# A mixture-of-experts stage with its output loads moved between the slot loads

## The chip, the cores and the metric

The kernel runs on one core of one Trainium2 chip. The time is the device time of one execution in microseconds (us), as a median over runs. The profile comes from one more execution of the same program.

## The reference, cut to what matters

A layer on x of 4 batches x 512 tokens x 256 channels: gated self and cross attention, then a gated feed-forward part in which each token goes to the best two of 8 experts.

```
x = x + tanh(g_xattn) * attention(layernorm(x), ctx)
t = layernorm(x)                            # 2048 tokens
logits = t @ router_w.T                     # 8 experts
vals, idx = top_k(logits, 2); gate = softmax(vals)
y_e = gelu(t @ w1[e]) @ w2[e]               # only for the two chosen e
x = x + tanh(g_ffn) * (gate_0 * y_idx0 + gate_1 * y_idx1)
```

## The kernel before, in words

The attention runs batch by batch up to about 475 us. While a batch's attention runs, the routing of the batch before it is worked out, and GpSimd scatters each normalised token row, twice, into `xs_dram` by an indirect DMA, so that the rows of one expert lie together in tiles of 128. Each row has its 256 channels as a high and a low half in fp16, and one more word: the number of the row of `ys_dram` where its output belongs. Rows of `xs_dram` that hold no token have a filler there, written at the start from `xn2`.

From about 476 us the expert stage works through 39 slots (`SLOTS`), one tile of 128 rows each. The first 17 (`FULL`) are tiles that are full already with the tokens of batches 0 to 2, so they need nothing of batch 3, whose last attention and routing steps (turning y, projection, norm, logits, `best_two`, `choose`, ranks, destinations, row scatters) are put between the slots 0 to 11. Slots 17 to 38 are planned last, in `rest_list`, and need all row scatters.

One slot s passes over the engines like this:
- the sync engine (SP) reads the tile's number into a register and loads the rows (`load_slot`, L626) into one of 4 buffers; it waits until slot s-4 was turned and its target was taken;
- TensorE turns the rows (L1711), forms the up product (L1722, 24 matmuls) and the down product (L1732, 12 matmuls). In its order the turn is two slots ahead and the up product one slot ahead of the down product;
- ACT copies the turned rows, applies gelu twice (L917 in f32, L918 in fp16) and copies the output out of PSUM (L924);
- VectorE copies the expert's weights into a buffer (`weights`, two slots ahead, L1340; the expert's number comes from a register load, L1336), forms the low half of the hidden tile (`hidden_low`, L1354) and works out the target rows of the outputs (`targets`, one slot ahead, L1346 and L1349);
- GpSimd scatters the outputs to `ys_dram` (L796). `stored(s)` is the wait for the landing of slot s's scatter.

Each engine runs its instructions in the order in which the code issues them; no scheduler moves them. Between them stand semaphores. All of the sync engine's DMAs go out on one hardware queue, GpSimd's indirect ones on a software queue.

At the end each token's two outputs are loaded back and added. For batches 0 to 2, whose outputs are complete once slot 30 (`OLD_END` - 1) is stored, `outputs_back(b)` loads 2 x 512 KB, and `sums(i)` adds them with two VectorE instructions for each of 12 tiles of 128 tokens (L1357). `SUMS_BEHIND` says how many sums stand behind which slot; the others follow slot 38. For batch 3, four loads of 256 KB (L664) wait until slot 38 is stored; then come eight last VectorE instructions and the two last stores. `weigh(1)` (four small VectorE instructions) makes the gates of batch 3. `result(b)` stores a batch.

## Time and profile before

| | |
|---|---|
| median of 3 runs | 623.89 us (623.29 to 623.95) |
| the profiled execution | 623.06 us, of which its span is 621.2 us |
| TensorE matmuls busy | 555.3 us, 89% |
| VectorE busy | 505.7 us, 81% |
| ACT busy | 368.9 us, 59% |
| GpSimd busy | 212.3 us, 34% |

A share of busy time is an average over stages with different limits: the attention, the expert slots and the end. The time line begins with the first instruction; the span ends with the last one. What is in brackets at a row's end is how long its engine stood idle before it, and what ended that. PE is TensorE, PEld its weight load, DVE is VectorE, POOL is GpSimd, SPq and DVEq are the sequencers of the sync engine and of VectorE.

### The profile page before, as it was taken

To read this page: it belongs to the slowest core of one execution; us is meant where nothing else is said; L and a number is where in the kernel's file an instruction comes from. 1 tells how busy PE (TensorE), PEld (TensorE's weight loads), DVE (VectorE), ACT (ScalarE), POOL (GpSimd) and SP (SyncE) were. 2 spreads that over 40 slices of the span, in tenths; PEclk is the share of its full clock that TensorE was granted. 3 is DMA by queue.
4 is the path that set the end of the run, shared out by engine and by line. 5 is a ranking of instruction groups with operands and counts; after the bars stand their busy time and mean duration, and the time that the engine had idled before them with its cause. 6 is when DMAs were issued, how large, how long until landed. Compare 5 with 4: busy or idle time off the path is not lost.

```text
span 621.2 us, 13857 instructions
## 1 busy us (share of the span) xinstructions
PE 555.3 (89%) x5236; PEld 291.2 (47%) x5236; DVE 505.7 (81%) x1159; ACT 368.9 (59%) x540; POOL 212.3 (34%) x281
## 2 busy tenths in 40 slices
PE   3999978899999899999899999999888978999980
PEld 2555333333233343343433333433324977899980
DVE  4676798899998899989898998787834798777877
ACT  4545515655665566567557657567578654566651
POOL 5200002133123232752241652252661366733330
PEclk9999999999999999999999999999999998999996
DMA  7879898199963142143131231131024223332376
GB/s 161 277 237 363 301 263 205 44 279 285 255 202 103 35 136 88 50 137 100 39 137 35 93 130 55 66 103 35 26 69 144 87 63 101 105 97 87 102 256 220
DMA packets 71761, 86.47 MB, mean 139 GB/s; under 512 B 8368, under 2 KB 63280, under 8 KB 71696
## 3 DMA queue, kind: packets, MB, share of 16 engines
q1 hardware_dynamic: 68288, 76.27, 41.0%
q0 software_dynamic: 3408, 9.33, 4.4%
q8 instruction: 42, 0.69, 0.5%
q14 instruction: 23, 0.19, 0.1%
HBM read 43.03 MB, written 42.55 MB: 138 GB/s over the span
## 4 chain that ended last, share of the span: by engine, by line
PE 57%; DVE 26%; issue 5%; POOL 5%; ACT 4%; DMA 2%; DVEq 0%; SPq 0%; POOLq 0%; ACTq 0%
PE bank L1636 11%; DVE negmax L1024 10%; PE bank L1722 6%; PE bank L1732 5%; PE bank L1532 5%; PE bank L1537 4%; PE bank L1679 4%; PE bank L1511 4%; PE bank L1682 4%; PE bank L1545 3%; PE bank L1518 2%; PE bank L1593 2%; POOL xs_dram L785 2%; ACT probs_mem L883 2%; PE bank L1557 2%
## 5 line engine op out<-in xcount | busy, mean ns | idle before, releaser
L883 ACT ACTIVATE probs_mem<-bank 128x1024 f32<-128x1024 f32 (+3 forms) x256 | 211.5, 864 | 141.6 <-PE bank L1682 140.3
L1024 DVE TENSOR_REDUCE negmax<-bank 128x1 f32<-128x512 f32 x256 | 159.5, 681 | 4.1 <-PE bank L1537 3.4
L1636 PE MATMUL bank<-probs_mem,v_all 128*32 128x512 f32 (+3 forms) x1024 | 115.9, 524 | 3.7 <-POOL probs_mem L742 2.5
L1679 PE MATMUL bank<-qk 64*128 64x512 f16 (+3 forms) x512 | 116.8, 343 | 1.3 <-ACT probs_mem L883 1.0
L1682 PE MATMUL bank<-maxrow,pick 64*128 64x512 f16 (+3 forms) x512 | 114.8, 338 | 0.0
L1537 PE MATMUL bank<-qk 64*128 64x512 f16 x256 | 86.9, 383 | 11.7 <-DVE negmax L1024 9.5
L741 POOL TENSOR_TENSOR pool_tick<-half_neg 128x1 f32<-128x1 f32 x64 | 12.5, 195 | 183.4 <-ACT probs_mem L883 182.7
L796 POOL DMA_INDIRECT ys_dram<-v_all,target x39 | 44.9, 1152 | 67.4 <-DVE target L1349 43.5
L1732 PE MATMUL bank<-qk,v_all 128*128 128x256 f16 x468 | 58.8, 276 | 9.0 <-DVE v_all L1354 9.0
L1537 PEld LDWEIGHTS bank<-qk 64*128 64x128 f16 x256 | 22.5, 93 | 84.0 <-DVE negmax L1024 59.1
L1722 PE MATMUL bank<-v_all,qk 128*128 128x128 f16 x936 | 58.9, 219 | 1.3 <-ACT v_all L910 1.3
L1532 PE MATMUL bank<-qk 64*128 64x128 f16 (+2 forms) x448 | 57.4, 243 | 1.5 <-DVE negmax L1024 0.4
L1722 PEld LDWEIGHTS bank<-v_all,qk 128*128 128x128 f16 x936 | 54.2, 98 | 1.6 <-ACT v_all L910 1.6
L1340 DVE COPY qk<-arena 128x4096 f16 x39 | 51.9, 1333 | 2.6 <-issue 1.5
L1034 DVE TENSOR_REDUCE negmax<-bank 128x4 f32<-128x512 f32 x64 | 42.9, 686 | 12.6 <-PE bank L1532 10.2
L769 POOL TENSOR_TENSOR arena<-w_early,arena 128x1024 f16<-128x1024 f32 x16 | 34.1, 2133 | 54.4 <-ACT arena L899 54.3
L1732 PEld LDWEIGHTS bank<-qk,v_all 128*128 128x128 f16 x468 | 44.3, 99 | 15.4 <-DVE v_all L1354 10.5
L1532 PEld LDWEIGHTS bank<-qk 64*128 64x128 f16 x448 | 26.6, 94 | 43.6 <-issue 23.1
L1679 PEld LDWEIGHTS bank<-qk 64*128 64x128 f16 x512 | 33.8, 94 | 26.5 <-issue 10.5
L1682 PEld LDWEIGHTS bank<-maxrow,pick 64*128 64x128 f16 x512 | 38.6, 95 | 12.4 <-issue 0.3
L1511 PE MATMUL bank<-arena,probs_mem 128*128 128x512 f16 x168 | 39.7, 388 | 3.7 <-ACT v_all L847 3.7
L742 POOL TENSOR_SCALAR_AFFINE_SELECT probs_mem<-probs_mem 128x512 f32<-128x512 f32 x64 | 40.7, 636 | 0.0
(217 smaller groups left out, 796.4 us busy)
## 6 DMA issues: line engine op xcount, KB each, us to landing
xs_dram<-xn SPq DMA_DIRECT2D x16, 1028.0 KB, 16.3
k_dram<-arena SPq DMA_DIRECT2D x32, 256.0 KB, 3.1
qk<-q_dram SPq DMA_DIRECT2D x16, 512.0 KB, 4.3
qk<-k_dram SPq DMA_DIRECT2D x16, 512.0 KB, 5.0
w_early<-in_L_ffn_w_dram SPq DMA_DIRECT2D x16, 512.0 KB, 3.8
v_all<-xs_dram SPq DMA_DIRECT2D x39, 128.5 KB
q_dram<-arena SPq DMA_DIRECT2D x16, 256.0 KB, 3.1
probs_mem<-ys_dram SPq DMA_DIRECT2D x6, 512.0 KB, 7.0
```

The source lines that it names most:

```text
L796: pool.indirect_dma_start(ys_dram[:, :], bass.IndirectOffsetOnAxis(ap=target[:, s:s + 1], axis=0), y_sb[:, s % RB, :], None).then_inc(s_ys ...
L883: act.activation(probs[:, u % 4, 2 * pair:2 * pair + 2, 0:n], bank[:, 2 * pair:2 * pair + 2, 0:n], ACT.Exp).then_inc(s_exp, 1)
L1024: ins = dve.tensor_reduce(negmax[:, par, q, c:c + 1], bk_, X, ALU.max, negate=True)
L1340: dve.tensor_copy(w_slot[:, s % RB].rearrange("p a l n -> p (a l n)"), we[:, bass.ds(e, 1)].rearrange("p e a l n -> p (e a l n)")).then_in ...
L1511: last = pe.matmul(bank[:, 3 + n % 4, :], w[:, at + k, m], a[:, k if nk > 1 else KT, :], start=(i == 0), stop=(i == len(passes) - 1))
L1532: return pe.matmul(bk_[:, to:to + keys.stop - keys.start], q_st[rows_of(j), slot, 0, j // 2, q * P:(q + 1) * P], k_st[rows_of(j), slot, 0, ...
L1537: return pe.matmul(bk_, q_st[rows_of(a), slot, 1, a // 2, q * P:(q + 1) * P], k_st[rows_of(a), slot, 1, a // 2, :], start=True, stop=True)
L1636: last = pe.matmul(bank[32 * j:32 * j + 32, SUM_BANK, q0:T], v_all[:, b if g >= 0 else b - 1, half, kt, h:h + 32], probs[:, kt, j, 0:T - q ...
L1679: pe.matmul(bank[:, j, 0:T - q0], k_st[rows_of(j), g, half, piece, kt * P:(kt + 1) * P], q_st[rows_of(j), g, half, piece, q0:T], start=Tru ...
L1682: last = pe.matmul(bank[:, j, 0:T - q0], pick[rows_of(j), 2 * half + j // 2, :], maxrow[rows_of(j), g % 2, q0:T], start=False, stop=True)
L1722: last = pe.matmul(bank[:, 2 + s % 2, m * P:(m + 1) * P], w_slot[:, s % RB, 0, w, at:at + P], xt[:, s % 2, 2 * a + k, :], start=(k == 0 an ...
L1732: last = pe.matmul(bank[:, 4 + s % 2, 0:C], h[:, s % 2, m, :], w_slot[:, s % RB, 1, w, m * C:(m + 1) * C], start=(m == 0 and h is h_hi and ...
```

## The change

Six edits stand in one diff.
- The loads of outputs of batches 0, 1 and 2 no longer follow the last slot load: `outputs_back(0)`, `(1)` and `(2)` stand behind the loads of slots 36, 37 and 38, and the wait for slots 27 to 30 being stored stands between the load of slot 36 and `outputs_back(0)`.
- The sums stand one behind slot 35, one behind 36 and two behind 37, eight at the end; before, three behind 37, three behind 38 and six at the end.
- Of the four late loads, the sync engine issues two, and ACT, behind its last activation, the other two on its own queue.
- `targets` is one instruction instead of two with a wait between: the filler is 1e9, and the target is the minimum of the row's word and the slot's unused row.
- The two lists of slots (`expert`, `tile_at`) are worked out with one slot per partition instead of all slots along a row, so each operation handles 8 or 16 elements per partition instead of 136 or 352. The readers take them from partition s.
- The register load of an expert's number is issued behind the weight copy of the slot before it instead of right ahead of its own copy.

```diff
-        SUMS_BEHIND = {SLOTS - 2: 3, SLOTS - 1: 3}
+        SUMS_BEHIND = {SLOTS - 4: 1, SLOTS - 3: 1, SLOTS - 2: 2}
...
+            expert = sb("expert", [P, 2], U32)
+            tile_at = sb("tile_at", [P, 2], U32)
+
+            def of_slot(of, s):
+                at, k = (s, 0) if s < FULL else (s - FULL, 1)
+                return of[at:at + 1, k:k + 1]
...
+            def outputs_late(eng, choice):
+                for h in range(2):
+                    at = choice * TILES * P + (B - 1) * T + h * 2 * P
+                    eng.dma_start(back_late[:, choice, 2 * h:2 * h + 2],
+                                  ys_dram[at:at + 2 * P].rearrange("(t p) c -> p t c", p=P)).then_inc(s_late[h], 16)
...
                 for s in range(RB, SLOTS):
                     load_slot(s)
-
-                for k in range(OLD_END - RB, OLD_END):
-                    sp.wait_ge(*stored(k))
-                for b in range(B - 1):
-                    outputs_back(b)
+                    if s == SLOTS - (B - 1):
+
+                        for k in range(OLD_END - RB, OLD_END):
+                            sp.wait_ge(*stored(k))
+                    if s >= SLOTS - (B - 1):
+                        outputs_back(s - (SLOTS - (B - 1)))
                 result(0)
                 for s in range(SLOTS - RB, SLOTS):
                     sp.wait_ge(*stored(s))
-                for h in range(2):
-                    for choice in range(2):
-                        at = choice * TILES * P + (B - 1) * T + h * 2 * P
-                        sp.dma_start(back_late[:, choice, 2 * h:2 * h + 2],
-                                     ys_dram[at:at + 2 * P].rearrange("(t p) c -> p t c", p=P)).then_inc(s_late[h], 16)
+                outputs_late(sp, 0)
...
                 act.activation(gap_e[:, OLD:], gap[:, OLD:], ACT.Exp).then_inc(s_gexp, 1)
+                act.wait_ge(s_pv, B * 32)
+                for s in range(SLOTS - RB, SLOTS):
+                    act.wait_ge(*stored(s))
+                outputs_late(act, 1)
...
-                    step(dve.tensor_tensor(at, spread(count[:, 0:REST], whole, 2),
-                                           spread(rest_plan["base"].rearrange("p h e -> p (h e)"), whole, 1), ALU.is_ge))
-                    step(dve.tensor_tensor(moved, at, spread(rest_plan["change"], whole, 1), ALU.mult))
-                    step(dve.tensor_reduce(sums[:, 1], moved, X, ALU.add))
-                    step(dve.tensor_tensor(moved, at, spread(next_expert[:].rearrange("p h e -> p (h e)"), whole, 1), ALU.mult))
-                    step(dve.tensor_reduce(sums[:, 0], moved, X, ALU.add))
-                    step(dve.tensor_tensor(sums[:, 1], sums[:, 1], count[:, 0:REST], ALU.add))
-                    dve.tensor_copy(expert[:, FULL:], sums[:, 0])
-                    dve.tensor_scalar(tile_at[:, FULL:], sums[:, 1], float(ROOM), None, ALU.min).then_inc(s_list, 1)
+                    dve.scalar_tensor_tensor(out=moved[:, 0], in0=base, scalar=slot_of,
+                                             in1=next_expert[:].rearrange("p h e -> p (h e)"), op0=ALU.is_le, op1=ALU.mult)
+                    step(dve.scalar_tensor_tensor(out=moved[:, 1], in0=base, scalar=slot_of, in1=rest_plan["change"],
+                                                  op0=ALU.is_le, op1=ALU.mult))
+                    step(dve.tensor_reduce(sums, moved, X, ALU.add))
+                    step(dve.tensor_tensor(sums[:, 1:2], sums[:, 1:2], slot_of, ALU.add))
+                    dve.tensor_copy(expert[:, 1:2], sums[:, 0:1])
+                    dve.tensor_scalar(tile_at[:, 1:2], sums[:, 1:2], float(ROOM), None, ALU.min).then_inc(s_list, 1)
...
-                    dve.scalar_tensor_tensor(out=place_f[:, s % RB:s % RB + 1], in0=xs_ids[:, s % RB], scalar=0.0,
-                                             in1=unused[:, s:s + 1], op0=ALU.is_equal, op1=ALU.mult).then_inc(s_empty, 1)
-                    dve.wait_ge(s_empty, s + 1)
-                    dve.scalar_tensor_tensor(out=target[:, s:s + 1], in0=xs_ids[:, s % RB], scalar=-1.0,
-                                             in1=place_f[:, s % RB:s % RB + 1], op0=ALU.add, op1=ALU.add).then_inc(s_target, 1)
+                    dve.tensor_tensor(target[:, s:s + 1], xs_ids[:, s % RB], unused[:, s:s + 1], ALU.min
+                                      ).then_inc(s_target, 1)
...
                 for s in range(SLOTS):
                     if s + 2 < SLOTS:
-                        weights(s + 2)
+                        weights(s + 2, e)
+                    if s + 3 < SLOTS:
+                        e = expert_of(s + 3)
                     hidden_low(s)
```

On VectorE, a steady slot of the loop held these instructions before, from one low half to the next weight copy (`ISA` rows are register operations).

```order
L1354 TENSOR_TENSOR v_all<-v_all 128x512
L1346 SCALAR_TENSOR_TENSOR place_f<-v_all,unused 128x1
L1349 SCALAR_TENSOR_TENSOR target<-v_all,place_f 128x1
L1336 TENSOR_LOAD expert
L1336 ISA x2
L1339 MEMSET ticks 128x1
L1340 ISA
L1340 COPY qk<-arena 128x4096
```

The same place of VectorE in the changed kernel, where L1366 is the low half, L1361 the target and L1355 the copy:

```order
L1366 TENSOR_TENSOR v_all<-v_all 128x512
L1361 TENSOR_TENSOR target<-v_all,unused 128x1
L1354 MEMSET ticks 128x1
L1355 ISA
L1355 COPY qk<-arena 128x4096
L1349 TENSOR_LOAD expert
L1349 ISA x2
```

The register load has moved from ahead of the memset and the copy to behind them, and one instruction is gone.

On the sync engine, the end of the program before, from the load of slot 38's rows on:

```order
L626 DMA v_all<-xs_dram 128x514
L632 DMA probs_mem<-ys_dram 128x4x256 x6
L640 DMA out_dram<-w_early 128x4x256
L664 DMA probs_mem<-ys_dram 128x2x256 x4
L640 DMA out_dram<-negmax 128x4x256
L640 DMA out_dram<-o_sb 128x4x256
L670 DMA out_dram<-xa 128x2x256 x2
```

And in the changed kernel, from the load of slot 36's rows on (L637 and L638 load a slot, L644 the outputs of a batch, L502 the late ones):

```order
L638 DMA v_all<-xs_dram 128x514
L644 DMA probs_mem<-ys_dram 128x4x256 x2
L637 TENSOR_LOAD tile_at
L637 ISA x2
L638 ISA
L638 DMA v_all<-xs_dram 128x514
L644 DMA probs_mem<-ys_dram 128x4x256 x2
```

Two batch loads now stand between the loads of slots 36 and 37, and two more ahead of slot 38's.

## Rows read from the trace of the kernel before

**Rows 1.** Timeline, steady slots: start us, us, engine, line, operation, count [idle before].

```profile
576.30 1.47 PE L1732 MATMUL bank<-qk,v_all 128*128 128x256 f16 x12
...
578.77 0.16 DVE L1349 SCALAR_TENSOR_TENSOR target<-v_all,place_f 128x1 uint32<-128x1 f32 x1
...
579.17 1.47 PE L1732 MATMUL bank<-qk,v_all 128*128 128x256 f16 x12
...
579.45 0.06 DVE L1339 MEMSET ticks<- 128x1 f32 x1 [0.53 <-issue]
```

**Rows 2.** Timeline of TensorE: down products of slots 8, 11; turn of slot 17.

```profile
511.94 1.48 PE L1732 MATMUL bank<-qk,v_all 128*128 128x256 f16 x12 [1.64 <-DVE v_all L1354]
...
524.01 2.74 PE L1732 MATMUL bank<-qk,v_all 128*128 128x256 f16 x12 [2.67 <-DVE v_all L1354]
...
537.34 0.40 PE L1711 MATMUL bank<-ident_h,v_all 128*128 128x128 f16 x4 [0.25 <-DMA v_all<-xs_dram]
```

**Rows 3.** Stretches: us, busy us and count per engine, granted clock, DMA, GB/s.

```profile
524.00:524.50 0.50, 0.48 (x3) 0.36 (x4) 0.47 (x3) 0.00 (x0) 0.50 (x1) 0.51 0.75 262
...
527.00:527.50 0.50, 0.50 (x8) 0.50 (x7) 0.42 (x3) 0.46 (x2) 0.25 (x1) 0.58 0.06 8
```

**Rows 4.** Timeline of VectorE: first copies, destinations, second list first and last.

```profile
472.43 2.36 DVE L1340 COPY qk<-arena 128x4096 f16 x2 [0.94 <-issue]
...
515.63 0.17 DVE L1144 CAST v_all<-v_all 128x8 uint32<-128x8 f32 x1
...
524.14 0.58 DVE L1227 TENSOR_TENSOR v_all<-count,v_all 128x352 f32<-128x352 f32 x1
...
527.29 0.17 DVE L1235 TENSOR_SCALAR tile_at<-v_all 128x22 uint32<-128x22 f32 x1
```

**Rows 5.** Chain of waits, pieces in order of time: start us, us, what.

```profile
530.95 3.47 DMA xs_dram<-v_all
...
535.18 2.11 DMA v_all<-xs_dram
```

**Rows 6.** Timeline of all engines, the end.

```profile
597.62 0.32 PEld L1711 LDWEIGHTS bank<-ident_h,v_all 128*128 128x128 f16 x4
...
601.49 2.84 DVE L1357 SCALAR_TENSOR_TENSOR w_early<-probs_mem,v_all,w_early 128x256 f32<-128x256 f32 x6
...
602.63 0.59 ACT L918 ACTIVATE v_all<-bank 128x512 f16<-128x512 f32 x1
...
604.25 0.68 DVE L1354 TENSOR_TENSOR v_all<-v_all 128x512 f16<-128x512 f32 x1
...
607.65 0.97 POOL L796 DMA_INDIRECT ys_dram<-v_all,target  x1 [1.88 <-ACT v_all L924]
...
613.99 1.80 DVE L1357 SCALAR_TENSOR_TENSOR xa<-probs_mem,v_all,xa 128x256 f32<-128x256 f32 x4
...
616.78 1.80 DVE L1357 SCALAR_TENSOR_TENSOR xa<-probs_mem,v_all,xa 128x256 f32<-128x256 f32 x4 [0.98 <-DMA probs_mem<-ys_dram]
```

**Rows 7.** Timeline of the sync engine's DMA issues, the end.

```profile
591.22 0.34 SPq L626 DMA_DIRECT2D v_all<-xs_dram  x1
...
610.14 1.90 SPq L664 DMA_DIRECT2D probs_mem<-ys_dram  x4
```

**Rows 8.** The lines L632 and L664 by themselves: durations, landing behind the issue.

```profile
DMA to landing us min/median/max: 4.6/7.0/10.0
...
L664 SPq DMA_DIRECT2D probs_mem<-ys_dram x4: 360/469/471, 610.1 to 611.6; - x4
...
DMA to landing us min/median/max: 2.8/3.7/5.2
```

**Rows 9.** Timeline of GpSimd, slot 8's output scatter and the first row scatters.

```profile
514.60 0.98 POOL L796 DMA_INDIRECT ys_dram<-v_all,target  x1 [3.19 <-ACT v_all L924]
516.08 1.68 POOL L785 DMA_INDIRECT xs_dram<-v_all  x1 [0.51 <-DVE v_all L1144]
518.06 1.02 POOL L785 DMA_INDIRECT xs_dram<-v_all  x1 [0.30 <-issue]
```

More of the change, by code:

```diff
@@ L81, in flamingo_layer @@
     ROW = 2 * C + 2
+    NOWHERE = 1e9
     xs_dram = nc.dram_tensor("xs_dram", [(ROOM + 1) * P, ROW], F16).ap()
@@ L473, in flamingo_layer @@
             target = sb("target", [P, SLOTS], U32)
-            place_f = sb("place_f", [P, RB], F32)
-            expert = sb("expert", [P, SLOTS], U32)
-            tile_at = sb("tile_at", [P, SLOTS], U32)
+            expert = sb("expert", [P, 2], U32)
[3 more added lines that the diff above has]
+                return of[at:at + 1, k:k + 1]
             chosen_bf = spare(0, [P, B, TT + 1, NE], BF16)
@@ L624, in load_slot @@
                         sp.wait_ge(s_target, s - RB + 1)
-                    tile = sp.value_load(tile_at[0:1, s:s + 1], min_val=0, max_val=ROOM)
+                    tile = sp.value_load(of_slot(tile_at, s), min_val=0, max_val=ROOM)
                     sp.dma_start(xs[:, s % RB], xs_tiles[bass.ds(tile, 1)].rearrange("s q n -> (s q) n")
@@ L684, in _ @@
                 pool.memset(negmax[:], 0.0).then_inc(s_consts, 1)
-                pool.memset(xn2[:].rearrange("p t c -> p (t c)")[:, 0:ROW // 2], 0.0).then_inc(s_consts, 1)
+                pool.memset(xn2[:].rearrange("p t c -> p (t c)")[:, 0:C], 0.0)
+                pool.memset(xn2[:].rearrange("p t c -> p (t c)")[:, C:C + 1], NOWHERE).then_inc(s_consts, 1)
                 pool.wait_ge(s_consts, 9)
@@ L1172, in first_list @@
                     change = spare(1, [P, NE], F32)
-                    at = spare(1, [P, FULL, NE], F32)
-                    moved = spare(1, [P, FULL, NE], F32)
-                    sums = spare(1, [P, 2, FULL], F32)
+                    moved = spare(1, [P, 2, NE], F32)
+                    sums = spare(1, [P, 2], F32)
                     tiles_of(0, 1, full, True)
@@ L1183, in first_list @@
                     step(dve.tensor_tensor(change, start[:, 1:], start[:, 0:NE], ALU.subtract))
-                    step(dve.tensor_tensor(at, spread(count[:, 0:FULL], [P, FULL, NE], 2), spread(base, [P, FULL, NE], 1),
-                                           ALU.is_ge))
-                    step(dve.tensor_tensor(moved, at, spread(change, [P, FULL, NE], 1), ALU.mult))
-                    step(dve.tensor_reduce(sums[:, 0], at, X, ALU.add))
-                    step(dve.tensor_reduce(sums[:, 1], moved, X, ALU.add))
-                    dve.tensor_scalar(expert[:, 0:FULL], sums[:, 0], -1.0, None, ALU.add)
-                    dve.tensor_tensor(tile_at[:, 0:FULL], sums[:, 1], count[:, 0:FULL], ALU.add).then_inc(s_list, 1)
+                    slot_of = count[:, SLOTS:]
+                    dve.tensor_scalar(moved[:, 0], base, slot_of, None, ALU.is_le)
+                    step(dve.scalar_tensor_tensor(out=moved[:, 1], in0=base, scalar=slot_of, in1=change, op0=ALU.is_le,
+                                                  op1=ALU.mult))
+                    step(dve.tensor_reduce(sums, moved, X, ALU.add))
+                    dve.tensor_scalar(expert[:, 0:1], sums[:, 0:1], -1.0, None, ALU.add)
+                    dve.tensor_tensor(tile_at[:, 0:1], sums[:, 1:2], slot_of, ALU.add).then_inc(s_list, 1)
                     step(dve.tensor_scalar(left, base, -1.0, float(FULL), ALU.mult, ALU.add))
@@ L1304, in _ @@
                 for choice in range(2):
-                    dve.scalar_tensor_tensor(out=ids[:, choice], in0=steps[:, 0:TILES], scalar=float(choice * TILES * P + 1),
+                    dve.scalar_tensor_tensor(out=ids[:, choice], in0=steps[:, 0:TILES], scalar=float(choice * TILES * P),
                                              in1=partition.broadcast_to([P, TILES]), op0=ALU.add,
@@ L1331, in _, with expert_of, weights @@
                 at, n = batch(B - 1, False, True, at)
-                def weights(s):
+                def expert_of(s):
                     if s in (0, FULL):
                         dve.wait_ge(s_list, 1 if s == 0 else 2)
-                    e = dve.value_load(expert[0:1, s:s + 1], min_val=0, max_val=NE - 1)
+                    return dve.value_load(of_slot(expert, s), min_val=0, max_val=NE - 1)
+                def weights(s, e):
                     if s >= RB:
@@ L1363, in _ @@
                 dve.memset(tick[:], 0.0)
-                weights(0)
-                weights(1)
+                e = expert_of(0)
+                for s in range(2):
+                    weights(s, e)
+                    e = expert_of(s + 1)
                 dve.wait_ge(s_step, step_done("cross"))
```

13 lines of the change are left out of this document (6 added, 7 removed).

## The prediction

> **What bounds the kernel now.** I read four views: the timeline of each engine through the expert stage (from 476 us), the chain of waits, the clock by stretches, and the sync engine's loads near the end. The attention part before 476 us is touched only by the shorter first list of slots, which the vector engine does in an idle stretch, and by one small memset at the start; I cost both at nothing.
>
> In the steady part of the expert loop TensorE sets the pace: its down product starts at 576.30 and again at 579.17, so a slot takes 2.87 us [rows 1]. VectorE is close behind: between the slot's target and the next ticks memset it stands idle for 0.53 us, which is the register load of the slot's expert [rows 1]. As long as nothing else is in the loop, VectorE keeps up. Where the router's work of the last batch is put into the slots it doesn't: TensorE waits 1.64 us before the down product of slot 8 and 2.67 us before that of slot 11, both for the low half of the hidden tile (L1354), that is for VectorE [rows 2]. After the second wait TensorE's clock stands at half, the 1.2 GHz level, from 524.0 to about 527.4 [rows 3], and the 12 matmuls of slot 11 take 2.74 us instead of 1.48 [rows 2].
>
> But these waits do not set the end. There is a second chain: destinations ready (L1144, 515.63) [rows 4]; GpSimd's four row scatters, two output scatters, a copy, four more row scatters; the last of them starts at 530.95 and has landed 3.47 us later; the sync engine then loads slot 17, 2.11 us [rows 5]; TensorE turns that slot at 537.34 after an idle 0.25 us [rows 2]. Both chains end together here, so an edit counts at 537 only if it moves both.
>
> At the end: ACT has slot 38's hidden tile at 602.63 + 0.59 = 603.22, but VectorE is in six weighted sums from 601.49 to 604.33 and takes the low half at 604.25 [rows 6]. Scatter of slot 38 at 607.65, four late loads issued from 610.14 for 1.90 us [rows 6, 7], the last landing 5.2 us after its issue at 611.57 [rows 8], the last four sums from 616.78 to 618.58 [rows 6], store, end.
>
> **The change, step by step.**
>
> 1. Targets. One 128x1 instruction and one wait less per slot, about 0.18 us of VectorE. Hidden in the steady slots.
>
> 2. The expert's register load now stands behind the weight copy of the slot before it. Does a register load run while a copy runs? The first two copies, with such a load between them, take 2.36 us together without a gap [rows 4], so I take it as hidden; the bound on the other side is that it still costs its 0.53 us, now between copy and low half. With step 1 VectorE needs 0.7 us less per slot.
>
> 3. The second list goes from 3.3 us of VectorE (524.14 to 527.46) [rows 4] to three operations on 16 elements, a short reduce and three tiny ones; by the 0.17 us of the tiniest [rows 4] and a little more for the wider, about 1.2 us, so 2.1 us less.
>
> I walked the slots with these costs, from slot 4, where VectorE still waits for ACT and nothing can move. Slot 5 comes behind one target and one register load with its gaps: 0.9 to 1.0 us earlier. Before slots 6 and 7 the router's work already covered the load, so they gain no more; slot 8 has one of each again, 1.65 us; the destinations have one more, 2.5 us; slot 11 one more, 3.3 to 3.5 us; slot 12 these and the 2.1 us of step 3, about 6 us. TensorE alone would be at the turn of slot 17 near 531. The load chain does not follow as far. Destinations are ready 2.5 us earlier, but GpSimd must first scatter slot 8's outputs, which follow slot 8's down product: 514.60 - 1.65 = 512.95, plus 0.98 and a 0.3 gap: first row scatter at 514.2 instead of 516.08, 1.85 us earlier [rows 9]. From there nothing is removed. A scatter beside a weight copy took 1.68 us against 1.02 us alone [rows 9]; with VectorE faster, one more copy falls among these scatters, -0.6. So slot 17's rows arrive 1.25 us earlier, near 536.1 (bounds: 0 with two more such meetings, 2.5 with none).
>
> The Trainium skill, DMA: Bandwidth & Descriptors, section SWDGE vs HWDGE vs iDMA, says that GpSimd writes its descriptors into SBUF, from which VectorE's two-port mode locks it out. By that rule every meeting costs; the two rows above agree.
>
> What is late next is TensorE's clock. TensorE now stands idle for some 5 us (531 to 536) right before the turn of slot 17, where before it stood idle at slot 11, off the end's chain. An idle 2.67 us was enough to drop the clock, an idle 1.64 us not [rows 2, 3]. 3.4 us at half clock [rows 3] do 1.7 us of work: -1.65 us, now on the path. Bounds: 0 if the clock stays, 2 if it stays low a little longer. Sum at slot 17: 1.25 - 1.65 = -0.4 us. From there TensorE is the bound up to slot 36 and nothing is gained.
>
> 4. Loads of outputs among the slot loads. The load of slot 36 goes out three slots ahead of slot 38's (591.22 [rows 7] - 5.7), about 585. The sync engine then waits for slot 30's scatter: down product 579.17 is slot 29's, plus 2.87, plus 2.66 as from 511.94 to 514.60 [rows 1, 2, 9], gives 584.70; plus 2.5 (607.65 to 610.14) [rows 6, 7] gives 587.2 to 587.8. The first pair, 1 MB, is issued then, and by the landing times of 4.6 us for the first of six and 10.0 for the last [rows 8] (the second, issued 0.8 later, lands near 6.1 us after the first's issue) it is in at 593.8. Slot 37's rows (issued 590.3 instead of 588.35) stand behind it on the same queue: in at 594.1, wanted at 594.75 (2.87 before 597.62). The second pair ends near 597.2, slot 38's rows behind it at 597.5 to 597.9, wanted at 597.62 [rows 6]. I take 0.2 us of wait there; bounds 0 and 3.4 (the last load's 10.0 us).
>
> 5. Sums. One behind slot 35, one behind 36, where VectorE has 0.6 to 1.5 us to spare, two behind 37. Two sums are 1.9 us: from 601.45 to 603.35, so slot 38's low half starts 0.9 us earlier. Eight sums follow instead of nine: 604.15 + 8 x 0.94 = 611.65, plus 0.87 for the gates: 612.5 (with the 0.2 above).
>
> 6. Late loads from two queues. Nothing stands behind ACT's two, since it has no more work. Slot 38's scatter lands 0.7 us earlier, 609.4; two loads per queue, the second at 609.9. Four issues took 1.90 us [rows 7], so 0.95 us is saved by issuing. The rule of the Trainium skill, DMA: Bandwidth & Descriptors, Issuing engines are not separate DMA queues, is that both queues feed the same 16 DMA engines and only issue time is saved; by it nothing beyond the 0.95 may be counted, and I count nothing more. The last landing was 5.2 us behind its issue, the first 2.8 [rows 8], with a store of 512 KB in between; 4 to 4.6 gives 613.9 to 614.5. VectorE does the first four late sums from 612.5 to 614.3, the last four to 616.2, instead of 618.58: 2.3 us. The stores behind are the same.
>
> Sum: -0.4 + 2.3 = 1.9 us. The profiled execution took 623.06 (span 621.2 and 1.86 around it), so 621.1 to 621.2; the median of the runs is 0.83 above the profiled one. Forecast: 622.0.
>
> **The rivals.**
>
> *The clock loss does not come, or the scatters meet fewer copies.* For it: a wait of 1.64 us left the clock alone. Against: 5 us is far more than 2.67. Gain 1.25 to 2.5 plus 2.3: 619.5 to 620.4. Chance 0.20.
>
> *The scatter chain does not move, and the clock is lost.* Two more copies beside scatters eat the 1.85. Then -1.65 + 2.3 = 0.65: 623.2. Chance 0.17.
>
> *Slot 38's rows stuck behind the outputs (slower).* The place is the turn of slot 38. If the second pair takes as long as the last of the six did, the rows come near 601 and TensorE waits 3.4 us: 622.0 + 3.2 = 625.2. It turns the sign at a wait of about 2.1 us. For it: the rows have only 0.1 to 0.6 us to spare by my walk, and the landing times grew from 4.6 to 10.0. Against: the growth is that of six in a row; here at most two stand ahead. Chance 0.10.
>
> *The late pair lands no earlier.* The stores of batches 1 and 2 now go out right behind two loads instead of four and share the engines with them; if the last load lands at 615.7, 1.1 us of the tail stays and half of step 5 with it: 623.2. Chance 0.08.
>
> **How the numbers follow.** My forecast has the rest, 0.45, and spans 621.2 to 622.9. A measurement can tell about 0.2%, 1.25 us, from no change, so faster means below 622.6. Faster: all of the first rival and nearly all of the forecast's own share, 0.62. Same: the two cases at 623.2 and the forecast's upper edge, 0.26. Slower: 0.12, the stuck rows and the worst of the scatter case. The range leaves out the slower rival's far half and the best of the first: 619.7 to 624.2.
>
> **What would show it.** Step 2: no idle time ahead of the ticks memset. Step 3: the waits before the down products of slots 8 and 11 shrink, that of slot 12 is gone. Load chain: TensorE's wait for slot 17's rows grows from 0.25 to 4 us or more, ending near 536, and the granted clock is 0.5 behind it. Step 4: a wait of TensorE for slots 37 or 38. Step 5: the last low half starts as ACT ends. Step 6: last late sums start near 614.4. The prediction is wrong if the clock stays at full behind the wait, or if TensorE waits at slot 38 for more than a microsecond.

## The result, and the profile after

The changed kernel takes 625.87 us (median of 7 runs, 624.98 to 626.85) and the kernel before, beside it, 623.29 (7 runs, 622.83 to 624.09): 1.0036 times the time, interval 1.0027 to 1.0045. The forecast was 622.0, inside 619.7 to 624.2, with 0.12 for slower. It is slower, by about 2.2 us by the ratio and 2.6 by the medians. The profiled execution took 624.98, the shortest of the seven; its span is 623.1 against 621.2: 1.9 us to account for. VectorE's busy time fell from 505.7 to 492.2 us all the same.

GpSimd in the changed kernel, from the output scatter ahead of the first row scatter (L795) to the last row scatter; L806 scatters outputs.

```profile
512.44 1.54 POOL L806 DMA_INDIRECT ys_dram<-v_all,target  x1 [2.48 <-ACT v_all L934]
514.29 0.97 POOL L795 DMA_INDIRECT xs_dram<-v_all  x1 [0.30 <-issue]
...
518.12 1.97 POOL L795 DMA_INDIRECT xs_dram<-v_all  x1 [0.30 <-ACT v_all L934]
520.39 1.74 POOL L806 DMA_INDIRECT ys_dram<-v_all,target  x1 [0.30 <-issue]
522.43 1.51 POOL L806 DMA_INDIRECT ys_dram<-v_all,target  x1 [0.30 <-issue]
523.95 0.20 POOL L787 COPY v_all<-ids 128x4 f32<-128x4 f32 x1
524.97 1.90 POOL L795 DMA_INDIRECT xs_dram<-v_all  x1 [0.82 <-POOL v_all L787]
527.17 1.83 POOL L795 DMA_INDIRECT xs_dram<-v_all  x1 [0.30 <-issue]
529.31 0.97 POOL L795 DMA_INDIRECT xs_dram<-v_all  x1 [0.30 <-issue]
530.58 2.01 POOL L795 DMA_INDIRECT xs_dram<-v_all  x1 [0.30 <-ACT v_all L934]
```

VectorE's weight copies in the same stretch, with the destinations (L1158) ahead:

```profile
512.52 0.17 DVE L1158 CAST v_all<-v_all 128x8 uint32<-128x8 f32 x1
...
518.01 1.23 DVE L1355 COPY qk<-arena 128x4096 f16 x1
...
520.79 1.22 DVE L1355 COPY qk<-arena 128x4096 f16 x1
...
522.61 1.22 DVE L1355 COPY qk<-arena 128x4096 f16 x1
...
524.78 1.22 DVE L1355 COPY qk<-arena 128x4096 f16 x1
...
527.66 1.22 DVE L1355 COPY qk<-arena 128x4096 f16 x1
...
530.53 1.22 DVE L1355 COPY qk<-arena 128x4096 f16 x1
```

Lay one over the other: from the first row scatter on there are six copies, and each falls on one scatter, which then takes 1.51 to 2.01 us; the scatters between them take 0.97. A seventh copy (from 512.64, not shown above) falls on slot 8's output scatter, which takes 1.54. Before, that output scatter took 0.98 [rows 9], four copies ran in the stretch behind it (from 516.41, 522.13, 527.97 and 530.74), and four scatters were stretched, to 1.49 to 1.86: the first row scatter [rows 9] and these, all from the kernel before:

```profile
521.99 1.49 POOL L796 DMA_INDIRECT ys_dram<-v_all,target  x1 [0.30 <-issue]
...
527.55 1.76 POOL L785 DMA_INDIRECT xs_dram<-v_all  x1 [0.30 <-issue]
...
530.95 1.86 POOL L785 DMA_INDIRECT xs_dram<-v_all  x1 [0.30 <-issue]
```

The destinations are ready 3.1 us earlier than [rows 4] has them and the first row scatter starts 1.79 us earlier than in [rows 9], but the last starts only 0.37 and ends only 0.22 us earlier than that of [rows 5].

TensorE in the changed kernel: down products (L1748) of slots 8 and 11, then the last before the turn of slot 17 (L1727), and what follows; L1738 is the up product.

```profile
509.78 1.48 PE L1748 MATMUL bank<-qk,v_all 128*128 128x256 f16 x12 [0.79 <-DVE v_all L1366]
...
519.90 1.48 PE L1748 MATMUL bank<-qk,v_all 128*128 128x256 f16 x12 [0.90 <-DVE v_all L1366]
...
528.53 1.47 PE L1748 MATMUL bank<-qk,v_all 128*128 128x256 f16 x12
537.07 0.61 PE L1727 MATMUL bank<-ident_h,v_all 128*128 128x128 f16 x4 [7.07 <-DMA v_all<-xs_dram]
537.48 2.77 PE L1738 MATMUL bank<-v_all,qk 128*128 128x128 f16 x24
540.03 2.77 PE L1748 MATMUL bank<-qk,v_all 128*128 128x256 f16 x12
```

The last down product ahead of the turn of slot 17, and the down product of slot 16, in the kernel before:

```profile
535.61 1.47 PE L1732 MATMUL bank<-qk,v_all 128*128 128x256 f16 x12
...
541.78 1.47 PE L1732 MATMUL bank<-qk,v_all 128*128 128x256 f16 x12
```

The waits of [rows 2] have shrunk from 1.64 and 2.67 to 0.79 and 0.90 us, and the down product of slot 11 runs at full clock. TensorE is 7.1 us ahead (528.53 for 535.61) and spends it in one wait of 7.07 us, until 537.07, against 537.34 before. Then two products run at half speed, 2.77 us each for 1.50 and 1.47. The clock by stretches (busy us per engine PE, PEld, DVE, ACT, POOL, then granted clock, DMA share, GB/s):

```profile
538.00:539.00 1.00, 1.00 (x13) 1.00 (x11) 0.00 (x0) 0.32 (x1) 0.00 (x0) 0.50 0.55 123
...
542.50:543.00 0.50, 0.50 (x8) 0.44 (x7) 0.10 (x2) 0.16 (x1) 0.00 (x0) 0.72 0.00 0
```

It is the 1.2 GHz level up to about 542.6, 5.5 us from the turn on. The down product of slot 16 starts at 544.25; before it started at 541.78, so the kernel is 2.47 us late here. The rows gave 0.27 us and the clock took 2.7.

The chain of waits, its DMA pieces from the last row scatter on and near the end:

```profile
530.58 3.53 DMA xs_dram<-v_all
534.89 2.13 DMA v_all<-xs_dram
...
594.12 6.99 DMA v_all<-xs_dram
...
612.63 4.31 DMA probs_mem<-ys_dram
```

Slot 38's rows now land 7.0 us behind their issue. The end, all engines (L644 loads a batch's outputs, L502 the late ones, L1369 sums):

```profile
590.07 0.94 SPq L644 DMA_DIRECT2D probs_mem<-ys_dram  x2
...
592.24 1.06 SPq L644 DMA_DIRECT2D probs_mem<-ys_dram  x2
...
601.16 0.40 PE L1727 MATMUL bank<-ident_h,v_all 128*128 128x128 f16 x4 [0.85 <-DMA v_all<-xs_dram]
...
606.08 0.59 ACT L928 ACTIVATE v_all<-bank 128x512 f16<-128x512 f32 x1
...
606.71 0.69 DVE L1366 TENSOR_TENSOR v_all<-v_all 128x512 f16<-128x512 f32 x1
...
610.12 0.97 POOL L806 DMA_INDIRECT ys_dram<-v_all,target  x1 [0.96 <-ACT v_all L934]
...
612.61 0.88 SPq L502 DMA_DIRECT2D probs_mem<-ys_dram  x2
612.63 0.96 ACTq L502 DMA_DIRECT2D probs_mem<-ys_dram  x2
...
617.03 3.51 DVE L1369 SCALAR_TENSOR_TENSOR xa<-probs_mem,v_all,xa 128x256 f32<-128x256 f32 x8 [1.52 <-DMA probs_mem<-ys_dram]
```

The account from the turn of slot 38 to the end: the down products of slots 35 and 36 start 3.90 us apart (598.84, 602.74) where a steady slot takes 2.87, so the late rows cost 1.03. The last low half starts 0.04 us behind the end of ACT's instruction, where [rows 6] has 1.03: 1.0 given back. From the down product of slot 38 to the issue of the late loads it is 5.15 us in both kernels. From that issue (612.61) to the end of the last sum (617.03 + 3.51 = 620.54) it is 7.93 us; [rows 6, 7] give 618.58 - 610.14 = 8.44: 0.5 given back. In all 2.47 + 1.03 - 1.0 - 0.5 = 2.0 us, for 1.9 in the spans.

### The profile page after: what moved, and what is told of

It reads as the page before. It is cut to its first block, busy times and chain, and to the rows that moved or that the text cites. A ratio compares the mean times of both kernels' runs of the same rounds, so it can differ in the third digit from the quotient of the medians.

```text
span 623.1 us, 13820 instructions
## 1 busy us (share of the span) xinstructions
PE 556.2 (89%) x5236; PEld 292.3 (47%) x5236; DVE 492.2 (79%) x1117; ACT 369.0 (59%) x540; POOL 220.8 (35%) x282
## 4 chain that ended last, share of the span: by engine, by line
PE 57%; DVE 25%; issue 5%; DMA 4%; ACT 4%; POOL 2%; SPq 2%; DVEq 0%; POOLq 0%; ACTq 0%
PE bank L1652 11%; DVE negmax L1038 10%; PE bank L1738 6%; PE bank L1748 6%; PE bank L1548 5%; PE bank L1695 4%; PE bank L1553 4%; PE bank L1698 4%; PE bank L1527 4%; PE bank L1561 3%; PE bank L1534 2%; PE bank L1609 2%; PE bank L1573 2%; ACT probs_mem L893 2%; DVE negmax L1048 2%
## 5 line engine op out<-in xcount | busy, mean ns | idle before, releaser
L806 POOL DMA_INDIRECT ys_dram<-v_all,target x39 | 50.8, 1302 | 61.6 <-DVE target L1361 40.4
L1748 PE MATMUL bank<-qk,v_all 128*128 128x256 f16 x468 | 58.8, 277 | 3.1 <-DVE v_all L1366 3.1
L1738 PE MATMUL bank<-v_all,qk 128*128 128x128 f16 x936 | 59.9, 221 | 1.3 <-ACT v_all L920 1.3
L1738 PEld LDWEIGHTS bank<-v_all,qk 128*128 128x128 f16 x936 | 55.1, 99 | 1.6 <-ACT v_all L920 1.6
L1366 DVE TENSOR_TENSOR v_all<-v_all 128x512 f16<-128x512 f32 x39 | 26.9, 690 | 36.3 <-ACT v_all L928 36.2
L1355 DVE COPY qk<-arena 128x4096 f16 x39 | 49.5, 1271 | 1.0 <-issue 1.0
L1748 PEld LDWEIGHTS bank<-qk,v_all 128*128 128x128 f16 x468 | 44.5, 99 | 9.1 <-DVE v_all L1366 4.1
```

The source lines that it names most:

```text
L806: pool.indirect_dma_start(ys_dram[:, :], bass.IndirectOffsetOnAxis(ap=target[:, s:s + 1], axis=0), y_sb[:, s % RB, :], None).then_inc(s_ys ...
L1738: last = pe.matmul(bank[:, 2 + s % 2, m * P:(m + 1) * P], w_slot[:, s % RB, 0, w, at:at + P], xt[:, s % 2, 2 * a + k, :], start=(k == 0 an ...
L1748: last = pe.matmul(bank[:, 4 + s % 2, 0:C], h[:, s % 2, m, :], w_slot[:, s % RB, 1, w, m * C:(m + 1) * C], start=(m == 0 and h is h_hi and ...
```

## The experiments

My theory after the result: the loss stands at slot 17 (rows no earlier, and the clock), the end gives about nothing. The rival: the changed end costs the time by itself, through slot 38's rows.

**Which half.** The first kernel is the changed one with the end of before, the second that of before with the changed end (the sums' places, the batch loads between slot loads, two queues). Cut from the first one's edit:

```diff
-        SUMS_BEHIND = {SLOTS - 4: 1, SLOTS - 3: 1, SLOTS - 2: 2}
+        SUMS_BEHIND = {SLOTS - 2: 3, SLOTS - 1: 3}
...
-                outputs_late(act, 1)
```

> The changed kernel with the end as before: outputs of batches 0 to 2 loaded behind the last slot load, sums 3 and 3, four late loads by the sync engine. The edits on VectorE stay (target in one instruction, short lists, register load behind the copy). Theory 1: the loss lies at slot 17, where TensorE now stands idle 7.07 us before the turn and then works 5.5 us at half clock, 2.7 us lost; so this kernel is 2.4 us slower than before, near 625.7, and its profile has the wait of about 7 us and a granted clock of 0.5 behind it. Rival: the loss comes from the loads among the slot loads; then this kernel is at 623, no slower than before.

> The kernel before with the changed end alone: output loads behind the loads of slots 36 to 38, sums 1, 1, 2, late loads from two queues. Theory 1: the wait for slot 38's rows costs 1.0 us, the low half of slot 38 comes 1.0 us earlier, the late loads give 0.5 us: 0.5 us faster than before, near 622.8. Rival (the loads carry the loss): 2 us or more slower, 625.5.

The first: 625.1 us, 1.0028 times before (1.0017 to 1.0040). The second: 623.35, 0.9994 (0.9986 to 1.0003). So the loss comes with VectorE's edits, which only save it work, and the end is worth nothing either way; the rival fell. In the second TensorE waits 0.35 us for slot 38's rows and its slots lose 0.5 us there, where the changed kernel's lose 1.0 with the same loads in the same order; the last sum ends 8.04 us behind the issue of the late loads.

**The clock.** TensorE is given 28 matmuls of 512 columns to do, into an unused bank, ahead of the turn of slot 17.

```diff
+                    if s + 2 == FULL:
+                        pe.wait_ge(s_ranked, 1)
+                        for _ in range(28):
+                            pe.matmul(bank[:, SUM_BANK, :].rearrange("p (i n) -> p i n", i=4), ident_bf[:],
+                                      future[:].unsqueeze(1).broadcast_to([P, 4, P]), start=True, stop=True)
```

> The changed kernel with 28 matmuls of 128x512 without use ahead of the turn of slot 17, 6.0 us of TensorE, in the time in which it waits for the slot's rows. Theory 1: the clock stays at 1.0 behind the wait, the down product of slot 16 comes 2.7 us earlier than in the changed kernel, and the time is near 623.2. Rival: what costs the time behind the wait is not the clock but the wait itself and the engines starting again; then the time stays near 625.9 or grows.

622.97 us, 0.9994 (0.9983 to 1.0006), where the changed kernel stands at 1.0036: useless work takes off some 2.6 us. TensorE in this kernel:

```profile
531.14 6.21 PE L1766 MATMUL bank<-future,ident_bf 128*128 128x512 bf16 x28
538.48 0.40 PE L1727 MATMUL bank<-ident_h,v_all 128*128 128x128 f16 x4 [1.13 <-DMA v_all<-xs_dram]
538.71 1.50 PE L1738 MATMUL bank<-v_all,qk 128*128 128x128 f16 x24
```

The rows come no earlier (this execution's expert stage starts at 477.50, 1.3 us later than the changed kernel's, and the turn stands 1.4 later), but behind an idle 1.13 us the up product takes 1.50 us instead of 2.77. The clock's loss is shown to be the greater part.

**The scatters.** If the copies are what stretches them, short copies must free them. Those of slots 12 to 18 move 64 of 4096 elements; the rest of these weights is left out, so the products of these slots are formed with old weights.

```diff
+                    n = 64 if 12 <= s <= 18 else 4 * W_COLS
```

> The changed kernel with VectorE's weight copies of slots 12 to 18 cut to 64 of 4096 elements (the rest of these slots' weights is left out, so the products of these slots are formed with old weights; all else stays). It measures what the copies cost GpSimd's scatters. Theory: in the changed kernel six scatters between 512 and 529 took 1.5 to 2.0 us instead of 0.97 (4.7 us above it together), each while a copy ran; without copies all take about 1.0 us, slot 17's rows arrive 4 to 5 us earlier, near 532.5, TensorE waits about 2.5 us instead of 7.07, and the time is 5 us below the changed kernel or more, near 620. Rival: the long scatters have another cause (DMA traffic, the descriptors of the transfers before); then they stay at 1.5 to 2.0 and TensorE's wait stays at 7 us.

618.79 us, 0.9917 (0.9902 to 0.9931). Its GpSimd, the first and the last of the second four row scatters, and its TensorE:

```profile
524.08 0.98 POOL L795 DMA_INDIRECT xs_dram<-v_all  x1 [0.82 <-POOL v_all L787]
...
527.91 0.97 POOL L795 DMA_INDIRECT xs_dram<-v_all  x1 [0.30 <-issue]
```

```profile
533.80 0.40 PE L1728 MATMUL bank<-ident_h,v_all 128*128 128x128 f16 x4 [2.10 <-DMA v_all<-xs_dram]
534.03 1.50 PE L1739 MATMUL bank<-v_all,qk 128*128 128x128 f16 x24
```

Eleven scatters of 0.96 to 0.98 stand in a row here, up to the last row scatter, and none is stretched; the rows come 3.3 us earlier although this execution's stage began 2 us later (its output scatter ahead of the row scatters starts at 514.45). An idle 2.10 us left the clock at full. The long copies are shown as the cause of the stretched scatters.

**The order of the scatters.** The second four row scatters go behind slot 9's output scatter instead of slot 10's.

```diff
-                    if s == AT_RANK + 2:
+                    if s == AT_RANK + 1:
```

> The changed kernel with the second four row scatters one output scatter earlier, behind slot 9's instead of slot 10's. Theory: what ends TensorE's wait before slot 17 is this chain on GpSimd, so it ends one output scatter (1.5 and its gap 0.3) earlier, 1.8 us, if the copy of the row numbers does not wait for the first four to land; the clock is still lost: 624.1. Rival: slot 10's outputs, now stored late, hold back ACT's output of slot 14 and with it the slots, and nothing is won.

622.75 us, 0.9991 (0.9983 to 1.0000). TensorE's turn of slot 17:

```profile
534.57 0.61 PE L1727 MATMUL bank<-ident_h,v_all 128*128 128x128 f16 x4 [4.61 <-DMA v_all<-xs_dram]
534.97 2.77 PE L1738 MATMUL bank<-v_all,qk 128*128 128x128 f16 x24
```

The time is better than the 624.1 expected. The rows come 2.5 us earlier, more than the one scatter taken out (1.51 + 0.30), since the last two-microsecond meeting now falls on an output scatter, behind the last row scatter. The clock is lost still.

**The copies held back.** VectorE waits for the landing of all row scatters ahead of the copy of slot 17's weights.

```diff
+                    if s + 2 == FULL:
+                        dve.wait_ge(s_dispatch, 16 * 2 * TILES)
```

> The changed kernel, with VectorE waiting for the landing of all row scatters before it copies the weights of slot 17, so that the copies of slots 17 and 18 don't run beside the last row scatters. Nothing is left out. Theory: these two copies stretched the last row scatters by 0.9 and about 1.0 us; without them the rows of slot 17 come 1.5 to 2 us earlier than 537.1, TensorE's wait falls from 7.07 to about 5.3 us, the clock is still lost: near 624.0. The copy of slot 17's weights and slot 15's low half still fit into the 2.9 us of the load and the up product behind it. Rival: the held copy is late for the up product of slot 17 or the low half of slot 15 for its down product, and what is won is lost: 625.5 or more.

624.04 us, 1.0013 (1.0002 to 1.0024). The last two row scatters take 0.97 each and slot 17 is turned at 535.58, 1.5 us earlier, after an idle 5.69; the clock is lost still. Holding VectorE back here has no price that shows.

**The register load.** In the changed kernel each expert's register load goes back ahead of its own copy.

```diff
+                    e = expert_of(s)
...
-                    if s + 3 < SLOTS:
-                        e = expert_of(s + 3)
```

> The changed kernel with the register load of the expert's number back ahead of its own copy. It asks whether a slower VectorE is any slower for the kernel. Theory: VectorE needs 0.5 to 0.6 us more in slots 4, 8 to 12; the destinations and slot 8's down product come 1 us later, but fewer copies meet the scatters behind them, and TensorE's wait at slot 17 shrinks by the time that it now waits earlier: rows within 0.7 us of 537.1, the wait about 4 us, clock lost: 626, within 1 us of the changed kernel. Rival: the chain starts later and ends later by all of it: 627.

624.84 us, 1.0016 (1.0007 to 1.0026), where 626 was expected. With a slower VectorE the kernel is no slower: TensorE's wait in the profile is 4.32 instead of 7.07 us and ends at 538.28, behind which the clock is lost all the same. This execution's expert stage starts 1.8 us later (478.02), so counted from it the rows come 0.6 us sooner; from the first row scatter to the last the excess over 0.97 us comes to 4.0 us, where the changed kernel has 5.1.

**The outputs' loads.** `outputs_back(0)` stays between slots 36 and 37, the other two follow slot 38; and the same with all four late loads on the sync engine's queue.

```diff
-                    if s >= SLOTS - (B - 1):
-                        outputs_back(s - (SLOTS - (B - 1)))
+                        outputs_back(0)
+                for b in range(1, B - 1):
+                    outputs_back(b)
```

> The changed kernel with only the outputs of batch 0 loaded between the loads of slots 36 and 37; those of batches 1 and 2 follow slot 38's. Theory: slot 38's rows waited 7.0 us behind 2 MB on the same queue, and TensorE 0.85 us for them; now only 1 MB stands ahead, the wait goes, and the time is 1.0 us below the changed kernel, near 624.9; the sums that come before slot 38's end need batch 0 alone. Rival: the queue is shared, not in order, so the rows stay late and nothing changes, or the sums of batch 1 now wait and give the 1.0 us back.

> The kernel with one pair of output loads ahead of slot 37 (e4) with the four late loads by the sync engine alone. It sizes the second queue. In the changed kernel all late loads had landed 4.4 us behind the first issue and the eight last sums ran in one piece; in the kernel before the last landed 6.6 us behind the first issue, with 1.8 us of sums behind it. Theory: the second queue gives 0.5 us, so this kernel is 0.5 us slower than e4, near 624.7. Rival: the queue does nothing, since both feed the same engines: equal to e4.

624.14 us, 1.0011 (1.0002 to 1.0020), and 624.44, 1.0017 (1.0007 to 1.0028). With one pair ahead TensorE waits for slot 37's rows instead (0.22 and 0.31 us) and for slot 38's not at all. What the slots lose in all from the down product of slot 34 to that of slot 36, against twice the steady 2.87 us, is 0.5 to 1.2 us in the eight profiles with two pairs ahead of slot 38 and 0 to 0.5 in the seven with one, so the second pair's price is about 0.6 us in the mean. The second queue can't be told from none. The expectation's reading that all late loads of the changed kernel had landed 4.4 us behind the first issue holds for the first pair alone; the last of them landed 6.0 behind it. In the first of these profiles only one product runs at half clock after an idle 7.30 us (the up product 2.67, the next down product 1.47), so the length of the slow stretch is not fixed.

**Another form of the copy.** Would a form with two inputs (the maximum of the weights and themselves) leave GpSimd alone? It was tried for slots 12 to 18 with the edits of the one pair ahead and of the order of the scatters, then alone, and then the first of these with one queue for the late loads.

```diff
+                    if 12 <= s <= 18:
+                        dve.tensor_tensor(to, from_, from_, ALU.max).then_inc(s_wslot, 1)
```

> The changed kernel with one pair of output loads ahead of slot 37, the row scatters one output scatter earlier, and the weight copies of slots 12 to 18 in another form: the maximum of the weights with themselves, a two-operand instruction that writes the same values, instead of a copy. No matmuls without use. Theory: the two-operand form does not hold up GpSimd, so all scatters take 0.97 us and slot 17's rows come 6 us earlier than in the changed kernel, near 531; VectorE's copy takes longer (2.2 to 4.4 us instead of 1.2), which at 2.2 keeps the slots' 2.87 us. TensorE then waits under 2 us, the clock stays, and the time is near 617.5. Rivals: the form takes 4.4 us and VectorE is the bound in seven slots (+1.5 us each in the worst case), so that it comes near 624; or it holds up GpSimd all the same, and the time is 622 with the clock lost.

> The changed kernel with only the weight copies of slots 12 to 18 written as the maximum of the weights with themselves. Theory: as for short copies, scatters at 0.97, TensorE's wait for slot 17's rows falls from 7.07 us to 2 to 3, clock kept: near 620. Rival: a longer copy on VectorE costs as much as the scatters win: 624 or more.

> As e9, with the four late loads by the sync engine alone. Theory after e7: both queues feed the same engines and the second one wins nothing: equal to e9 within 0.3 us. Rival: 0.5 us slower.

628.52 us, 1.0071 (1.0058 to 1.0084); 630.39, 1.0109 (1.0096 to 1.0123); 629.0, 1.0091 (1.0076 to 1.0106). The theory fell. A copy and a scatter of the first of them:

```profile
525.44 2.28 DVE L1359 TENSOR_TENSOR qk<-arena 128x4096 f16 x1
```

```profile
525.70 2.88 POOL L796 DMA_INDIRECT xs_dram<-v_all  x1 [0.81 <-POOL v_all L788]
```

The form takes twice as long and holds the scatters longer, so the rows come later and TensorE idles 9.07, 10.51 and 9.02 us. They are, against their intent, the double dose of the suspected cost: more VectorE time beside the scatters, later rows.

**The cures together.** One pair ahead, the order of the scatters, and 20 filling matmuls (of those in the clock's experiment); then also the copies held back, with 14 matmuls; then that with one queue for the late loads.

```diff
+                        for _ in range(20):
...
+                        for _ in range(14):
```

> The changed kernel with three cures: one pair of output loads ahead of slot 37, the row scatters one output scatter earlier, and 20 matmuls of 128x512 without use ahead of the turn of slot 17. Theory: 1.0 + 1.8 + the clock's 1.4 to 2.7 below the changed kernel, near 621.0, and below the kernel before by 2 us. Rival: the cures share one gain (a shorter wait keeps the clock by itself, or the late part absorbs what is won), and it stays near 622.5.

> All cures together: one pair of output loads ahead of slot 37, the row scatters one output scatter earlier, the copies held as in the run before, 14 matmuls of 128x512 without use ahead of the turn of slot 17. Theory: rows another 1.5 to 2 us earlier than in the combination before (620.15): 618.5. Rival: with the shorter wait the held copies come to bound slot 17 and 18, and it stays at 620.

> As the run before, with the four late loads by the sync engine alone, for a second look at the second queue. Theory: no difference beyond the intervals (within 0.3 us). Rival: the queue's 0.95 us of saved issuing counts in full: 0.9 us slower.

620.15 us, 0.9945 (0.9932 to 0.9958); 620.1, 0.9939 (0.9927 to 0.9952); 620.09, 0.9952 (0.9935 to 0.9969). All three beat both kernels, by 3.0 to 3.8 us against before and, by the ratios, over 5 against the changed one. TensorE in the first of them:

```profile
530.18 4.48 PE L1767 MATMUL bank<-future,ident_bf 128*128 128x512 bf16 x20
535.51 0.40 PE L1728 MATMUL bank<-ident_h,v_all 128*128 128x128 f16 x4 [0.85 <-DMA v_all<-xs_dram]
```

Holding the copies adds nothing that can be told, nor does the second queue take anything off.

## Why the prediction was wrong

**The walk of VectorE: right in kind, a little short.** The forecast had slot 8 1.65 us earlier, the destinations 2.5, slot 11 3.3 to 3.5 and slot 12 about 6. Measured: 2.2, 3.1, 4.1 and 7.1, and TensorE idle from 530.0; 0.3 us of each is that the whole expert stage starts 0.32 us earlier (476.19 for 476.51), for which I had nothing. The second list takes 1.03 us (519.83 to 520.86) for the 1.2 taken. The first row scatter was put at 514.2 and starts at 514.29, which is luck: slot 8's output scatter starts 0.5 us sooner than forecast (512.44 for 512.95) and takes 1.54 us, a copy beside it, where 0.98 was put. The register load is hidden: the memset and the copy follow the target at once, where [rows 1] has 0.53 us.

**The failed step: "one more copy falls among these scatters, -0.6. So slot 17's rows arrive 1.25 us earlier."** Two more fell among them, and a third on slot 8's output scatter ahead. The excess over 0.97 us, from the first row scatter to the last, is 0.71 + 0.52 + 0.79 + 0.89 = 2.9 us over the four of before and 1.00 + 0.77 + 0.54 + 0.93 + 0.86 + 1.04 = 5.1 over the six of after: 2.2 more, where 1.79 had been gained. That the last scatter still ends 0.22 us earlier comes from GpSimd's copy (0.20 instead of 0.52) and from small excesses of 0.05 to 0.13 on scatters of before that are gone. The number was in the prediction itself: if VectorE and TensorE run 6 us ahead at slot 12 and a slot takes 2.87 us, two more slots' copies are pulled into the same stretch, and one scatter pays for each. The bound "0 with two more such meetings", that is three more in all, was stated and was nearly the case: three more came, and 0.27 us was left. The rival in which two eat the whole 1.85 us does not add up at the forecast's own 0.6 us a meeting; in the stretch a meeting cost 0.52 to 1.04. Nor is it so that every meeting costs, as the prediction took it from two rows and the rule that it cited; the last section has those that don't. With the short copies the rows come 3.3 us earlier, or some 5 counted from their own scatters' start.

**The clock: right in kind, mis-sized.** The wait came as forecast and dropped the clock. The term was 1.65 us, from the 3.4 us at half clock of [rows 3], with a bound of 2; in the profiled execution it is 2.7, since the half level lasts 5.5 us. In the other kernels that lost it, it lasted from about 3 us (the first kernel of the experiments, the one with the end of before) to 5.5, so the clock's price is 1.5 to 2.7 us. The spread of the changed kernel's runs, 1.9 us, is not explained by it: the profiled execution has the lowest mean granted clock of the seven, 0.977, and nearly the shortest span. With both steps put right, slot 17 gives 0.27 - 2.7 = -2.4 instead of -0.4 us.

**Loads among slot loads: mis-sized.** The forecast had 0.2 us of wait at slot 38; TensorE idles 0.85 there and the slots lose 1.03, which is where the prediction put its own sign of being wrong, a microsecond. The first pair was issued at 590.07, which is the forecast's 587.6 plus the 2.47 us lost by then, and was in at 595.7, 0.5 us sooner than forecast in the same measure. The second pair, issued from 592.24, was in at 600.7, that is 1.1 us later than forecast, and slot 38's rows right behind it: the third pair, issued 0.4 us behind the rows, is my guess for what shared its time, and no run has it apart. The six loads land 4.1, 5.2, 6.7, 7.9, 8.2 and 9.3 us behind their issues. The rival of the stuck rows asked for 3.4 us and did not come to that.

**The sums: right.** 0.9 us forecast for the last low half, 1.0 measured.

**The late loads: wrong in size, and in what they wait for.** Beside the low half the forecast had 2.3 + 0.2 - 0.9 = 1.6 us; 0.5 came. The step "Four issues took 1.90 us [rows 7], so 0.95 us is saved by issuing" did not come through to the end: both pairs are issued by 613.6, 1.0 us after the first issue, but they land 3.6 to 5.5 us behind their issues instead of 2.8 to 5.2 [rows 8]. What the sums wait for is now the first pair, not the last: it is in 4.3 us behind the first issue, where before it was in after 3.5, and the last pair is in after 6.0 instead of 6.6. Before, the first four sums ran under the last pair's transfers; now all eight follow the wait, in 3.51 us. The forecast had them start 3.1 us behind the issue (612.5 for 609.4), and they start 4.42 behind. In all the profiles the late sums start 3.8 to 4.7 us behind the first issue with two queues and 3.6 to 3.9 with one, and from the issue to the end of the last sum two queues took 7.93 us in the changed kernel and 7.78 to 8.16 in the eleven others, one queue 8.44 before and 7.12 to 8.51 in four others: transfers, not issues, end the wait. The prediction cited the Trainium skill, DMA: Bandwidth & Descriptors, Issuing engines are not separate DMA queues, for an upper limit of the gain; its other half, that the time to initiate is usually small beside the DMA itself, is what the rows bear out: 0.36 to 0.49 us to issue one of these loads, 3.6 to 5.5 until it lands.

The sum was 1.9 us faster and the spans are 1.9 slower: of these 3.8 us 2.0 stand at slot 17 (half of it the rows, half the clock), 0.8 at slot 38's rows and 1.1 in the late loads, less 0.1 for the low half.

## What to carry to other kernels

When an engine is made faster while another chain sets the end, work out what it will do in the time it gains: here 7 us of lead were three more weight copies, and each fell on a scatter that everybody waited for. Several short waits that become one long one ahead of a steady stretch cost the clock behind it, which filling matmuls bought back. And before bulk loads go ahead of a small urgent one on the same queue, add up what has not yet landed when it is issued.

## What the runs showed of the hardware

**Copies and scatters.** A 128x4096 fp16 copy of 1.22 us adds 0.52 to 1.04 us to a scatter of 0.97 us on GpSimd that it overlaps, in the 10 meetings of the two profiles between the first row scatter and the last. What it adds depends on which starts first. In all the profiles, from 476 to 600 us, a scatter that starts while a copy runs ends 0.8 to 0.9 us behind the copy's end, in some 350 cases; one that starts up to 0.5 us ahead of the copy ends 0.11 to 0.13 behind it, in 87. One that starts 0.58 us or more ahead takes its 0.97, in 33 of 34, and there the copy is often the longer one, as in the steady slots of the kernel before:

```profile
587.57 0.97 POOL L796 DMA_INDIRECT ys_dram<-v_all,target  x1 [1.91 <-DVE target L1349]
...
588.15 1.41 DVE L1340 COPY qk<-arena 128x4096 f16 x1
```

I had not expected the two-input form to hold a scatter too: beside it, at 2.28 us, a scatter that starts while it runs takes 2.06 to 2.96 and again ends 0.8 to 0.9 behind it. The six that had started 0.2 to 0.4 us ahead of it took 0.97. The Trainium skill, SBUF — State Buffer, Who interferes with whom, says that a VectorE instruction with two SBUF inputs contends with a GpSimd instruction that reads SBUF; the runs agree where the VectorE instruction is the first of the two. The low half (128x512, two inputs too, 0.69 us) does the same: in the kernel with the copies held back the scatter ends 0.84 us behind the low half, with no copy near.

```profile
526.86 0.69 DVE L1366 TENSOR_TENSOR v_all<-v_all 128x512 f16<-128x512 f32 x1 [0.96 <-ACT v_all L928]
```

```profile
527.05 1.34 POOL L795 DMA_INDIRECT xs_dram<-v_all  x1 [0.30 <-issue]
```

**The clock.** An idle 1.64 us [rows 2] and 2.10 us left TensorE at 2.4 GHz; 2.67, 4.32, 4.61 and more dropped it to 1.2. How long the half level stayed from the turn on, 3 to 5.5 us, did not follow the length of the wait (7.30 us: about 3; 4.32 us: 5.5).

**A queue.** 128 KB issued behind 2 MB of loads on the same queue, half of them landed within 1.6 us of its issue, landed 7.0 us behind its issue; the median of all 39 slot loads is 2.2.
